# New channel and frequency orders in four DRAM bounces of a four-layer convolution kernel

### What is the reference?

```
x = x + L0(gn(x))   # template search, softmax, small dense layers, crop, decode, paste back
x = x + L1(gn(x))   # 2-D real FFT, 3x3 complex convolution over frequencies, inverse FFT
x = x + L2(gn(x))   # 3x3 convolution, 16 -> 16 channels, last row and column zeroed
x = x + L3(gn(x))   # two sign gates on the halves of the channels

gn(v): 8 groups of 2 channels; (v - mean) / sqrt(var + 1e-5) over (2, 64, 64)
L1:  X = rfftn(x);  Y = conv3x3(X, w_real + i w_imag) + bias;  irfftn(Y)
L2:  y = conv3x3(x, K);  y = y * (row < 63) * (col < 63)
```

### What was edited?

The four bounces keep their DRAM contents apart from order. The frequencies or rows are now the outer part of the partition order on the plain side (frequency, channel parity), so that a partition's 8 channels stand side by side in DRAM and the 64 to 128 partitions of a transfer follow each other. On the windowed side one transfer covers all 64, 96 or 128 partitions (window position, channel) in place of one transfer for each 16; for `zs` its order goes from (window position, real or imaginary, channel) to (real or imaginary, window position, channel). The tables (`dft`, `idft`, taps, signs, bias) are permuted to fit. For `y2s` all 11 blocks of all 6 positions are now stored, and the zero row that was written to `y2s` once is replaced by a multiplication with the table `live` in the addition of layer 3. For `xs` and `y2s` the plain side keeps its partition order (channel parity, row) and only the channel order within a row of DRAM changes.

```diff
...
-    k["dft"] = np.kron(np.eye(2), f)
-    k["idft"] = np.kron(np.eye(2), g)
+    k["dft"] = np.kron(np.eye(2), f).reshape(128, 2, N).transpose(0, 2, 1).reshape(128, 128)
+    k["idft"] = np.kron(np.eye(2), g).reshape(2, N, 128).transpose(1, 0, 2).reshape(128, 128)
+    k["live"] = (np.arange(128) % N != N - 1)[:, None] * 1.0
...
+        ZL, YL, XL = SH * NA, 2 * SH * NH, SH * N
+        zs = nc.dram_tensor("zs", (72, C, ZL), F32).ap()
+        ys = nc.dram_tensor("ys", (2 * KB, 2 * C, YL), F32).ap()
+        xs = nc.dram_tensor("xs", (68, C, XL), F32).ap()
+        y2s = nc.dram_tensor("y2s", (66, C, XL), F32).ap()
...
                 sp.wait_ge(on["dft_copied"], t * per["dft_copied"] + per["dft_copied"])
-                for h in range(2):
-                    for a, b, to in ((0, 32, 1), (32, 33, 33), (33, 49, 38), (49, 64, 54)):
-                        dst = zs[to:to + b - a].rearrange("k (p h) n -> k h p n", h=2)[:, h]
-                        sp.dma_start(dst, rows(work, 64 * h + a, 64 * h + b, ZZ, (SH * NA, 8), (1, SH * NA))).then_inc(on["z_stored"], 16)
+                for a, b, to in ((0, 32, 1), (32, 33, 33), (33, 49, 38), (49, 64, 54)):
+                    sp.dma_start(flat(zs, to * C * ZL, (8 * ZL, 2 * (b - a)), (1, 8 * ZL)), rows(work, 2 * a, 2 * b, ZZ, (1, 8 * ZL))).then_inc(on["z_stored"], 16)
 
             def half_windows_back(t):
                 sp.wait_ge(on["z_stored"], t * per["z_stored"] + per["z_stored"])
                 passed(sp)
-                for w in range(4):
-                    for part in range(2):
-                        s0, p0 = 36 * part + w, 32 * w + 16 * part
-                        sp.dma_start(rows(work, p0, p0 + 16, VV, (SH * NA, KB), (1, SH * NA)), zs[s0:s0 + 33:2].rearrange("b c n -> c b n")).then_inc(on["v_loaded"], 16)
+                for part in range(2):
+                    sp.dma_start(rows(work, 64 * part, 64 * part + 64, VV, (ZL, KB), (1, ZL)),
+                                 flat(zs, 36 * part * C * ZL, (ZL, 64), (2 * C * ZL, KB), (1, ZL))).then_inc(on["v_loaded"], 16)
 
             def half_mixed(t):
 
                 sp.wait_ge(on["mixed_copied"], t * per["mixed_copied"] + per["mixed_copied"])
                 for par in range(2):
-                    for w in range(2):
-                        for part in range(2):
-                            p0 = 64 * par + 32 * w + 16 * part
-                            dst = ys[part, w:w + 33:2, :, par * SH * NH:(par + 1) * SH * NH].rearrange("b c n -> c b n")
-                            sp.dma_start(dst, rows(fcb, p0, p0 + 16, 0, (SH * NH, KB), (1, SH * NH))).then_inc(on["y_stored"], 16)
+                    sp.dma_start(flat(ys, par * SH * NH, (YL, 64), (4 * C * YL, KB), (1, SH * NH)),
+                                 rows(fcb, 64 * par, 64 * par + 64, 0, (SH * NH, KB), (1, SH * NH))).then_inc(on["y_stored"], 16)
                 sp.wait_ge(on["y_stored"], t * per["y_stored"] + per["y_stored"])
                 passed(sp)
-                for h in range(2):
-                    for a, b, part, k in ((0, 32, 0, 0), (32, 33, 0, 32), (33, 49, 1, 1), (49, 64, 1, 17)):
-                        d = ys[part, k:k + b - a].rearrange("k (p h) n -> k h p n", h=2)[:, h]
-                        sp.dma_start(rows(work, 64 * h + a, 64 * h + b, YK, (2 * SH * NH, 8), (1, 2 * SH * NH)), d).then_inc(on["y_loaded"], 16)
+                for a, b, part, k in ((0, 32, 0, 0), (32, 33, 0, 32), (33, 49, 1, 1), (49, 64, 1, 17)):
+                    sp.dma_start(rows(work, 2 * a, 2 * b, YK, (1, 8 * YL)),
+                                 flat(ys, (4 * k + part) * 8 * YL, (16 * YL, 2 * (b - a)), (1, 8 * YL))).then_inc(on["y_loaded"], 16)
 
             def half_columns(t):
 
@@ -414,26 +410,20 @@
                 passed(sp)
                 sp.wait_ge(on["b_xn_rest"], t * per["b_xn_rest"] + 2)
                 for h in range(2):
-                    dst = xs[1:65].rearrange("k (p h) n -> k h p n", h=2)[:, h]
-                    sp.dma_start(dst, rows(work, 64 * h, 64 * h + 64, XNB, (SH * N, 8), (1, SH * N))).then_inc(on["xn2_stored"], 16)
+                    sp.dma_start(flat(xs, (C + 8 * h) * XL, (C * XL, 64), (1, 8 * XL)), rows(work, 64 * h, 64 * h + 64, XNB, (1, 8 * XL))).then_inc(on["xn2_stored"], 16)
                 sp.wait_ge(on["xn2_stored"], t * per["xn2_stored"] + per["xn2_stored"])
                 passed(sp)
-                for w in range(8):
-                    sp.dma_start(rows(work, 16 * w, 16 * w + 16, V2, (SH * N, WB), (1, SH * N)), xs[w:w + 61:6].rearrange("b c n -> c b n")).then_inc(on["v2_loaded"], 16)
+                sp.dma_start(view(work, V2, (XL, WB), (1, XL)), flat(xs, 0, (XL, 128), (6 * C * XL, WB), (1, XL))).then_inc(on["v2_loaded"], 16)
 
             def half_back(t):
                 sp.wait_ge(on["conv2_copied"], t * per["conv2_copied"] + per["conv2_copied"])
                 passed(sp)
                 sp.wait_ge(on["edge_cleared"], t * per["edge_cleared"] + 1)
-                for w in range(6):
-                    nb = WB if w < 3 else WB - 1
-                    dst = y2s[w:w + 6 * (nb - 1) + 1:6].rearrange("b c n -> c b n")
-                    sp.dma_start(dst, rows(work, 16 * w, 16 * w + 16, Y2O, (SH * N, nb), (1, SH * N))).then_inc(on["y2_stored"], 16)
+                sp.dma_start(flat(y2s, 0, (XL, 96), (6 * C * XL, WB), (1, XL)), rows(work, 0, 96, Y2O, (XL, WB), (1, XL))).then_inc(on["y2_stored"], 16)
                 sp.wait_ge(on["y2_stored"], t * per["y2_stored"] + per["y2_stored"])
                 passed(sp)
                 for h in range(2):
-                    d = y2s[0:64].rearrange("k (p h) n -> k h p n", h=2)[:, h]
-                    sp.dma_start(rows(work, 64 * h, 64 * h + 64, 0, (SH * N, 8), (1, SH * N)), d).then_inc(on["y2_loaded"], 16)
+                    sp.dma_start(rows(work, 64 * h, 64 * h + 64, 0, (1, 8 * XL)), flat(y2s, 8 * h * XL, (C * XL, 64), (1, 8 * XL))).then_inc(on["y2_loaded"], 16)
...
                 dve.wait_ge(on["y2_loaded"], t * per["y2_loaded"] + per["y2_loaded"])
                 xh = half(i, 0, (512, 8), (1, 256))
-                nc.vector.tensor_tensor(xh, xh, view(work, 0, (256, 8), (1, 256)), ALU.add).then_inc(on["x3_ready"], 1)
+                nc.vector.scalar_tensor_tensor(xh, view(work, 0, (256, 8), (1, 256)), tab["live"][:, :], xh, ALU.mult, ALU.add).then_inc(on["x3_ready"], 1)
...
```

More of the change, by code:

```diff
@@ L62 @@
     "b_squares": 3, "b_sums": 3, "b_variance": 3, "b_deviation": 3, "b_stats": 3, "b_scales": 3, "b_xn_ready": 3, "b_xn_rest": 3,
[L63 to L66, removed]
+    "b_link": B_LINKS, "moments": 1, "dft": 5, "dft_copied": 5, "z_stored": 64, "v_loaded": 32,
+    "mixed": 5, "mixed_copied": 5, "y_stored": 32, "y_loaded": 64, "corr": 1, "corr_copied": 1, "idft": 4,
+    "x2_ready": 4, "xn2_stored": 32, "edge_cleared": 1, "v2_loaded": 16, "conv2": 6, "conv2_copied": 6,
+    "y2_stored": 16, "y2_loaded": 32, "x3_ready": 1, "gate_prod": 2, "gate_sum": 4, "gated": 4, "added": 1,
     "turned": 4, "turned_copied": 4, "out_stored": 64,
@@ L111, in constants @@
     k["sel"] = sel.reshape(128, 2048)
[L113 to L118, removed]
+    sa = np.ones((2, 4, C, 2, 2, 2, C // 2))
+    sa[1, :, :, :, :, 0] = -1
+    sb = np.ones((2, 4, C, 2, 2, 2, C // 2))
+    sb[1, :, :, :, :, 1] = -1
+    sb[0, :, :, :, :, 0] = -1
+    sb[1, :, :, :, :, 0] = -1
     k["sign_a"], k["sign_b"] = sa.reshape(128, 64), sb.reshape(128, 64)
@@ L169, in layouts @@
     real, imag = a["L1_conv_w_real"], a["L1_conv_w_imag"]
-    pl = np.zeros((3, 2, 4, 2, C, 2, 2, C), np.float32)
+    halves = lambda m: m.reshape(C // 2, 2, C // 2, 2).transpose(1, 0, 3, 2).reshape(C, 2, C // 2)
+    pl = np.zeros((3, 2, 2, 4, C, 2, 2, 2, C // 2), np.float32)
     for t_ in range(3):
         for b in range(3):
-            wr, wi = real[:, :, 2 - t_, 2 - b], imag[:, :, 2 - t_, 2 - b]
+            wr, wi = halves(real[:, :, 2 - t_, 2 - b]), halves(imag[:, :, 2 - t_, 2 - b])
             for w_ in range(2):
                 for part in range(2):
[L176 to L179, removed]
+                    pl[t_, 0, part, w_ + b, :, w_, :, part] = wr
+                    pl[t_, 0, part, w_ + b, :, w_, :, 1 - part] = wi
+                    pl[t_, 1, part, w_ + b, :, w_, :, part] = wi
+                    pl[t_, 1, part, w_ + b, :, w_, :, 1 - part] = wr
     w["taps"] = pl.reshape(6, 128, 64).transpose(1, 0, 2)
-    w["l1_bias"] = np.stack([np.stack([a["L1_conv_b_real"], a["L1_conv_b_imag"]])] * 2).reshape(1, 64)
+    b = np.stack([a["L1_conv_b_real"], a["L1_conv_b_imag"]]).reshape(2, C // 2, 2).transpose(2, 0, 1)
+    w["l1_bias"] = np.stack([b, b]).reshape(1, 64)
     kw = a["L2_conv_K"].reshape(C, 3, 3, C)
@@ L187, in layouts @@
             for w_ in range(6):
-                t[ky, w_ + kx, :, w_] = kw[:, ky, kx]
+                t[ky, w_ + kx, :, w_] = halves(kw[:, ky, kx]).reshape(C, C)
     w["l2_taps"] = t.reshape(3, 128, 96).transpose(1, 0, 2)
@@ L195 @@
```

(5 more changed lines are left out.)

### What did one profiled run look like?

How to read it: one execution, slowest core, us unless ns; L and a number is a source line. 1 busy time by engine, 2 the same in 40 slices (tenths; PEclk the granted TensorE clock), 3 DMA queues, 4 the chain that set the end, 5 groups by cost and what they waited for, 6 DMA issues and landing times.

```text
span 24683.3 us, 264646 instructions
## 1 busy us (share of the span) xinstructions
PE 14774.1 (60%) x105344; PEld 8550.8 (35%) x105344; DVE 9074.9 (37%) x10394; ACT 6106.0 (25%) x12350; POOL 365.3 (1%) x72
## 2 busy tenths in 40 slices
PE   4656566566565665666656656566566566665664
PEld 2333333333333333333333333333333333333332
DVE  2334333333343333333433333334333333343332
ACT  1222222222222222222222222222222222222222
POOL 0000000000000000000000000000000000000000
PEclk8777777777777777777777777777777777777776
DMA  3555555555555555555565555555555555555554
GB/s 70 92 89 88 97 84 90 93 89 92 89 87 97 83 91 91 89 93 88 85 97 84 94 89 89 92 87 88 95 85 94 87 90 94 86 88 94 88 92 72
DMA packets 3168198, 2198.61 MB, mean 89 GB/s; under 512 B 1328960, under 2 KB 3124959, under 8 KB 3142215
## 3 DMA queue, kind: packets, MB, share of 16 engines
q1 hardware_dynamic: 3167262, 2183.38, 54.0%
HBM read 1335.71 MB, written 713.02 MB: 83 GB/s over the span
## 4 chain that ended last, share of the span: by engine, by line
PE 36%; DMA 28%; SPq 15%; DVE 11%; issue 5%; ACT 5%; ACTq 0%; DVEq 0%
DMA work<-zs 11%; PE PS L1079 10%; PE PS L1277 5%; DMA work<-xs 4%; PE PS L1258 3%; SPq L385 3%; PE PS L1306 3%; SPq L403 3%; PE PS L1292 3%; PE PS L1307 3%; PE PS L1308 3%; DVE work L947 3%; PE PS L1316 3%; DMA out_dram<-work 2%; DMA work<-ys 2%
## 5 line engine op out<-in xcount | busy, mean ns | idle before, releaser
L1079 PE MATMUL PS<-cut,t_toep 128*111 128x416 f32 x7680 | 4398.0, 738 | 122.4 <-DMA cut<-frm 122.4
L1277 PE MATMUL PS<-work,mix_w 128*64 128x68 f32 x16384 | 1096.8, 303 | 2501.3 <-DMA work<-zs 2501.3
L1079 PEld LDWEIGHTS PS<-cut,t_toep 128*111 128x111 f32 x7680 | 1414.3, 185 | 2905.5 <-issue 2760.2
L981 DVE TENSOR_TENSOR x<-x,PS 128x256 f32<-128x256 f32 x1024 | 385.9, 419 | 4428.1 <-PE PS L1294 4428.1
L1277 PEld LDWEIGHTS PS<-work,mix_w 128*64 128x64 f32 x16384 | 1038.1, 178 | 2538.0 <-issue 2417.3
L507 ACT ACTIVATE work<-PS 96x504 f32<-96x504 f32 (+4 forms) x1920 | 1010.2, 555 | 3414.1 <-PE PS L1308 2622.5
L507 ACT ACTIVATE fcb<-PS 128x476 f32<-128x476 f32 (+2 forms) x896 | 611.1, 682 | 4392.2 <-PE PS L1277 3254.1
L1258 PE MATMUL PS<-work,t_dft 128*128 128x469 f32 (+1 forms) x1280 | 799.1, 794 | 919.8 <-DVE work L966 919.8
L994 DVE TENSOR_TENSOR x<-x,work 128x2048 f32<-128x2048 f32 x128 | 293.5, 2293 | 2829.2 <-DMA work<-y2s 2829.2
L507 ACT ACTIVATE cut<-PS 32x112 f32<-32x112 f32 (+1 forms) x2560 | 987.1, 386 | 1218.7 <-PE PS L1142 1150.9
L621 ACT ACTIVATE work<-x,bsmall 128x64 f32<-128x64 f32 x3072 | 1059.7, 427 | 248.8 <-DVE bsmall L939 248.8
(11 more groups left out here) (164 smaller groups left out, 20804.2 us busy)
## 6 DMA issues: line engine op xcount, KB each, us to landing
work<-zs SPq DMA_DIRECT2D x1024, 284.8 KB, 13.6
work<-xs SPq DMA_DIRECT2D x1024, 176.0 KB, 7.1
ys<-fcb SPq DMA_DIRECT2D x1024, 144.5 KB, 3.4
raw<-x_dram SPq DMA_DIRECT2D x1024, 128.0 KB, 2.7
cut<-frm SPq DMA_DIRECT2D x256, 512.0 KB, 16.7
frm<-pd SPq DMA_DIRECT2D x512, 256.0 KB, 7.5
cut<-rnd SPq DMA_DIRECT2D x512, 256.0 KB, 10.2
xs<-work SPq DMA_DIRECT2D x256, 512.0 KB, 5.3
```

The lines of the kernel that those rows point to most:

```text
L1079: ins = mm(bank(j, 0, CM, 0, (XS, 32), (1, XS)), view(tab["toep"], CM * e, (1, CM)), view(cut, 1 + 64 * 32 * j + 2 * e, (64, 32), (3, XS)) ...
L1277: ins = mm(o, l, row(r_), start=j == 0 and m == 0, stop=m == len(terms) - 1 and n1 > 0, skip_group_check=True)
```

### How long did it take before?

| | |
|---|---|
| time, median of 3 runs | 24680.22 us (24653.6 to 24682.83) |
| span of the profiled execution | 24683.3 us |
| TensorE matmuls busy | 14774.1 us (60%) |
| TensorE weight loads busy | 8550.8 us (35%) |
| VectorE busy | 9074.9 us (37%) |
| ScalarE busy | 6106.0 us (25%) |
| mean busy share of the 16 DMA engines, queue q1 | 54.0% |
| moved by DMA | 2198.61 MB in 3168198 packets, mean 89 GB/s |
| chain that ended last | TensorE 36%, DMA 28%, SyncE's queue (SPq) 15%, VectorE 11%, ScalarE 5% |

### What was expected?

Waits through the DRAM bounces were taken as the bound: 22 us and 11 us per half, 33 of 385.7 us a pass, counted as 31, 1,980 us over 64 passes, giving 22,700 us, range 22,100 to 23,600 us.

### Faster or slower?

The edit saved 10.0% of the run time.

| | before | changed |
|---|---|---|
| time, median | 24679.05 us (4 runs) | 22201.56 us (4 runs, 22195.26 to 22205.5) |
| ratio | 1 | 0.900, 95% interval 0.8989 to 0.9011 |
| span of the profiled execution | 24683.3 us | 22193.4 us |
| TensorE waits for the zs load, in all | 2501.3 us | 1383.3 us |
| share of the chain: DMA, SyncE's queue | 28%, 15% | 20%, 6% |

The kernel became 2,477 us faster, 38.7 us in each of the 64 passes.

A forecast was written before the change was run, and what follows sets the result against it.

The forecast's parts named there:

- The zs load, once wide: Load back of zs, 2.3 MB: from 122 GB/s to near 210 GB/s, losing 7 to 8 us of 19.08 us.
- The xs load should lose about 5 us: Load back of xs, 1.4 MB, 10.66 us after its last issue: about 5 us less at near 210 GB/s.
- A second half should gain 22 us, a first half 11: Second half: all bounce savings exposed, 22 us; first half: only the zs side comes through, about 11 us.
- the 31 us a pass: Gain counted per pass: 33 us, less some waiting taken over by layer 0's transfers; 1,980 us in all.
- The template convolution should cover the xs and y2s bounces of a first half: First half: TensorE's 26.00 us stretch covers these bounces and part of ys; about 11 us of gain remain.
- Transfers of layer 0 in the same queue: Layer 0's transfers take over some of the waiting, so 31 us a pass are counted, not 33.
- The issuing of the zs store: Store to zs, 6.28 us of issuing for 8 transfers: halved or better, about 3 us.
- The ys store and load: Bounce through ys: from 16 issues to 6, about 4 us together.
- the xs store and the y2s bounce: Store to xs, and store and load of y2s: perhaps 3 us together.
- If the loads kept 122 GB/s: Case where only issuing shrinks: gain about 12 us a pass, some 23,900 us in all; no chance of its own.
- The extra operand of the addition: Addition in layer 3: the extra operand costs little; no figure given.
- The opposite case: Wide transfers in 8 KB runs load 16 DMA engines unevenly: bounces 1 to 3 us longer, about 25,000 us; slower: 0.05.

### Why was the prediction right, and where it was too small?

The change makes the kernel 2,477 us faster, and the main cause is the width of two loads: zs, the load in front of the products of the mix, and xs, the load in front of the 3x3 convolution. (A pass is 8 samples, taken in two halves of 4; there are 64 passes.) With the zs and the xs load divided again into transfers of 16 neighbouring partitions, and nothing else undone, the kernel took 23,774 us: those two loads carry 1,572 us of the gain. It is the set of partitions that are written at one time, not the count or size of the transfers: the same 8 transfers of 16 partitions, placed on every second partition, gave 22,376 us, and 8 transfers over all partitions gave 22,211 us, against 22,202 us for the change itself. The rates say the same. By its own packets, in the means of first and second halves, a load moved 109 to 131 GB/s on 16 neighbours, 182 to 213 GB/s on 16 partitions with gaps, 176 to 213 GB/s on 64 partitions and 247 to 280 GB/s on 128. The Trainium skill, page SBUF — State Buffer, section on the DMA port swizzle, has the rule: 4 neighbouring partitions and the 4 that lie 32 further share a port, so 16 neighbours reach 4 ports, 64 neighbours 8, and 128 all 16; its table gives 104, 196 and 328 GB/s at 1 MiB. The order and the steps of this case agree with it; the rates measured here are somewhat above the table's on 16 neighbours and below it on 128, and for this kernel they decide. Worked out by the same rule, 16 partitions with a step of 2, 4 or 8 reach 8 ports, and they did load at the rate of 64 neighbours.

One thing these runs leave together: which rows of DRAM are read at one time changes along with the partitions that are written. How closely the rows of a block lie in DRAM does not order the rates (16 neighbouring rows were slow, 64 or 128 neighbouring rows and every second, fourth or eighth row fast), but no run held one side fixed and moved the other.

Point by point:

- The zs load, once wide, should come near the 210 GB/s of the y2s load and lose 7 to 8 us. Right in size: it lost 8.1 us in the first half and 8.0 us in the second. The two rates behind it, 122 and 210 GB/s, were read as those of the loads but count all traffic of their stretches. In the 7.00 us at 210 GB/s the y2s load has 1.05 MB, or 150 GB/s, and the rest is layer 0's `cut<-rnd`; from its first packet to its last y2s moved 191 GB/s, and zs 117 before and 195 after. Both readings are too high, and the difference they give (19.1 to 11.1 us) is that of the packets (19.8 to 11.8 us in a first half); that it fits so closely is in part luck.
- The xs load should lose about 5 us. This is a mis-sized term. It was priced at the 210 GB/s of a load over 64 partitions, but it covers 128 and moved 272 to 280 GB/s. Where it is exposed, in the second half, it lost 6.5 us, and 0.4 us of that went into waiting for TensorE.
- A second half should gain 22 us, a first half 11: measured 24.2 and 14.6 us. What the sum left out is TensorE's clock. After an idle time of 6.2 us (in front of the 3x3 convolution of a second half) or 2.3 us (in front of the inverse transform of a first half), in the mean, part of its work ran at a granted clock of 0.50. In the changed kernel it goes into both without idling and at 1.00: the 3x3 convolution of a second half went from 17.29 to 14.78 us, the inverse transform and what follows it in a first half from 20.50 to 18.16 us. These 4.8 us a pass, with the 1.1 to 1.5 us of the xs load, are some 6 of the 7.7 us by which the 31 us a pass fell short of 38.7. The first of the two follows from the wide loads: with both narrow again, the 3x3 convolution of a second half took 17.29 us again. The second does not: the inverse transform of a first half stayed at 18.16 us.
- The template convolution should cover the xs and y2s bounces of a first half. So it did: the xs load there became 6.9 us shorter, and its data then waited 7.35 us for TensorE.
- Transfers of layer 0 in the same queue should take over some of the waiting, 2 us a pass. They do, by about 1 us: TensorE waited for layer 0's copies (`cut<-frm`), which its template products need, 122.4 us in all before and 177.8 us in the changed kernel, 1.9 and 2.8 us a pass. With the zs load a further 1.1 us shorter (8 transfers over all partitions) it waited 264.4 us, 4.1 us a pass, and the first half was no shorter (169.28 against 168.15 us). The first half now hangs on layer 0's own load and copies.
- The issuing of the zs store should shrink by about 3 us: it fell from 6.28 to 3.97 us, the store as a whole by 2.0 and 1.8 us. But fewer issues are not what shortened it: with seven transfers in place of four the store took 6.86 us against 6.93 in a first half. What did is not shown.
- The ys store and load should give about 4 us together, the xs store and the y2s bounce 3: in the second half 3.4 and 3.1 us. The y2s store over 96 partitions in one transfer, divided again into six, grew by 2.3 us, and the ys store in eight in place of two by 0.8 and 1.6 us. So for these two the division is the cause; whether by the number of transfers or by their width of 16 partitions is not shown.
- If the loads kept 122 GB/s, 23,900 us were expected: the run with narrow loads is this case, at 122 and 126 GB/s of all traffic, and took 23,774 us.
- The extra operand of the addition should cost little: the addition went from 2,293 to 2,352 ns, over 128 halves 8 us in all.

The opposite case, that long runs are spread badly over the engines, did not arise: with the runs in DRAM cut to 1 KB the kernel took 22,309 us, 108 us more.

What stays open: undone one at a time, the loads (1,572 us), the division of the other transfers (326 us) and the run length (108 us) make 2,006 of 2,477 us. The other 471 us show only when several are undone at once. Part of it can be placed: the clock of the inverse transform in a first half (2.3 us a pass, 150 us in all) came back in none of the runs (18.16 to 18.17 us in each), since each alone still let the ys load land before TensorE ran out of work, or within 0.1 us of it; and the zs store kept 6.9 to 7.4 us in each. No run undid two of them together, so this is read from the stage lengths and not shown.

### What carries over to other kernels?

Look at the rate of a load with its engines full: some 110 to 130 GB/s of its own packets, against 190 or 275, is a matter of which partitions are written together, and a transfer over 16 neighbouring partitions is the poor case even when eight of them queue back to back. Put the window position beside the channel in the partition order, so that one access pattern covers 64 or, better, 128 partitions; failing that, take every second partition. And price a shorter wait with the clock in mind: what TensorE does after it may get faster too, while a wait that another engine's work covers gives nothing.

### What did the runs show of the hardware that was not expected?

- 16 partitions with a step of 2, 4 or 8 load at the rate of 64 neighbours (182 to 213 against 176 to 213 GB/s by their own packets), with packets of the same size. For zs they were even faster than the 64-partition transfers of 1.1 MB, 13.1 to 13.2 against 14.2 us.
- The xs load as one transfer of 1.4 MB, or as 8 of a tenth to a fifth of it, lands at the same time within 0.6 us (6.72 against 7.28 us), and the kernel's time is 22,202 against 22,211 us.
- Runs of 8.5 KB against 1 KB in DRAM were worth only 0.4 to 0.6 us on a store of 1.1 MB.
- For the zs store 7 transfers cost no more than 4 (6.86 against 6.93 us in a first half), while for the y2s store 6 of 16 partitions in place of 1 of 96 cost 2.3 us.
